# Column attention gathered into one step, and the gates of the differential heads kept by features

**Profile.** The page is one execution under the profiler, slowest core; times in us unless marked ns, Lnnn a source line. Parts: engine busy times, 40 slices in busy tenths (PEclk is TensorE's granted clock), DMA queues, the critical chain, the costliest instruction groups (busy, mean ns, idle before and its releaser), DMA issues. The chain is left out here.

```text
span 8614.3 us, 112394 instructions
## 1 busy us (share of the span) xinstructions
PE 6580.7 (76%) x38053; PEld 3398.6 (39%) x38053; DVE 4856.1 (56%) x11496; ACT 3514.4 (41%) x8218; POOL 1175.0 (14%) x1713
## 2 busy tenths in 40 slices
PE   4797876968678786778769786696876978677876
PEld 2243433434434443334434343343443434333443
DVE  2485644856367644666348564485635755367644
ACT  1164422735246342454325452364523625245342
POOL 0011101210022101121011110111101210012101
PEclk9898877978679787788778886798877978689787
DMA  1210012001020001200012001200103000020001
GB/s 49 55 30 1 16 33 67 16 12 25 13 68 16 15 21 33 55 8 16 21 38 59 1 16 33 67 16 1 30 19 67 16 15 21 23 66 9 16 21 35
DMA packets 239836, 245.28 MB, mean 28 GB/s; under 512 B 75228, under 2 KB 184096, under 8 KB 239040
## 3 DMA queue, kind: packets, MB, share of 16 engines
q1 hardware_dynamic: 229984, 221.70, 11.0%
q10 hardware_dynamic: 9216, 15.77, 0.7%
HBM read 158.74 MB, written 77.24 MB: 27 GB/s over the span
## 5 line engine op out<-in xcount | busy, mean ns | idle before, releaser
L833 DVE TENSOR_REDUCE partmax<-PS 114x1 f32<-114x342 f32 x5760 | 2617.5, 505 | 697.5 <-PE PS L707 552.2
L796 ACT ACTIVATE P<-PS 114x342 f32<-114x342 f32 x4192 | 1626.2, 460 | 1279.9 <-PE PS L727 877.6
L707 PE MATMUL PS<-k_pair,q_pair 96*114 96x342 bf16 (+1 forms) x1584 | 614.0, 431 | 353.4 <-PEq L52 202.8
L743 PE MATMUL PS<-P,vv 114*32 114x342 f32 x8384 | 821.8, 467 | 0.0
L796 ACT ACTIVATE gates<-PS 114x342 f32<-114x342 f32 x1424 | 553.3, 461 | 203.6 <-PE PS L727 173.7
L707 PE MATMUL PS<-FB 96*114 96x342 bf16 (+1 forms) x1584 | 539.4, 357 | 13.1 <-DVE partmax L833 11.8
L707 PEld LDWEIGHTS PS<-k_pair,q_pair 96*114 96x114 bf16 (+1 forms) x1584 | 245.2, 156 | 697.3 <-DVE partmax L833 328.6
L727 PE MATMUL PS<-q_pair,k_pair 99*114 99x342 bf16 (+1 forms) x1584 | 500.9, 326 | 0.0
L707 PE MATMUL PS<-tmp 96*114 96x342 bf16 (+1 forms) x1296 | 483.0, 412 | 16.7 <-DVE partmax L833 14.3
L727 PE MATMUL PS<-FB 99*114 99x342 bf16 (+1 forms) x1584 | 461.7, 323 | 8.2 <-ACT P L796 4.1
L727 PE MATMUL PS<-parts 99*114 99x342 bf16 (+1 forms) x1296 | 408.4, 318 | 61.3 <-ACT P L796 44.9
(11 more groups left out here) (477 smaller groups left out, 11418.5 us busy)
## 6 DMA issues: line engine op xcount, KB each, us to landing
P<-scr_w SPq DMA_DIRECT2D x384, 171.0 KB, 3.3
scr_qa<-parts SPq DMA_DIRECT2D x16, 384.8 KB, 5.7
scr_ka<-P SPq DMA_DIRECT2D x16, 384.8 KB, 6.5
scr_qa<-parts SPq DMA_DIRECT2D x24, 256.5 KB, 8.4
scr_ka<-P SPq DMA_DIRECT2D x24, 256.5 KB, 7.4
q_pair<-scr_qa SPq DMA_DIRECT2D x32, 192.4 KB, 3.9
tmp<-scr_qa SPq DMA_DIRECT2D x32, 192.4 KB, 5.4
scr_qa<-parts SPq DMA_DIRECT2D x8, 769.5 KB, 8.5
```

The source lines that it names most:

```text
L707: last = nc.tensor.matmul(o[:, 0:CW], q[0:rows_a, t // 3, PT * (t % 3):PT * (t % 3) + PT], chunk(k[0:rows_a], kc), start=True, stop=not (m ...
L743: last = nc.tensor.matmul(accumulator(s, u), vv[:, j, 32 * v:32 * v + 32], ring(m, u), start=(j == 0), stop=(j == n_keys(stages[s][1]) - 1))
L796: nc.scalar.activation(ring(m, u), PS[0:PT, n % 3, 0:CW], ACT.Exp).then_inc(raised, 1)
L833: nc.vector.tensor_reduce(part[:, s % 2, row_of(u), t % 3, kc:kc + 1], PS[0:PT, 3 + n % 3, 0:CW], AX.X, ALU.max).then_inc(taken, 1)
```

**Timings so far.**

| what | value |
|---|---|
| median of the runs | 8625.09 us |
| the profiled execution | 8615.87 us |
| its span | 8614.3 us, mean granted TensorE clock 0.81 |
| TensorE busy | 6580.7 us (76%) |
| VectorE busy | 4856.1 us (56%) |
| ScalarE busy | 3514.4 us (41%) |
| GpSimd busy | 1175.0 us (14%) |
| first element, 1122.2 to 1147.2 us (column attention ahead of its scores) | TensorE busy 12.67 of 25.00 us, granted clock 0.50 |
| last gate multiplication of the heads, L847 on VectorE | 8 times, 357 ns each |
| gate multiplications L683 on GpSimd | 88 times, 524 ns each |
| copy of the turned heads, L1505 on VectorE (128x342 out of PSUM) | 48 times, 515 ns each |
| a VectorE product with one operand in PSUM, L1020 (85x342) | 384 times, 507 ns each |

**Task.**

```python
def _L0_attn_ref(x, ...):                     # differential attention, 8 heads of 32
    ...
    out = jnp.einsum('bhij,bhjd->bhid', attn, v)
    mu = jnp.mean(out, axis=-1, keepdims=True)
    var = jnp.var(out, axis=-1, keepdims=True)
    out = (out - mu) * jax.lax.rsqrt(var + LN_EPS) * ln_gamma + ln_beta
    out = out * (1.0 - LAMBDA_INIT)
    out = out.transpose(0, 2, 1, 3).reshape(b, n, H * 2 * DH)
    gates = x @ Wg + bg
    out = out * jax.nn.sigmoid(gates)
    return out @ Wout + bout

def _L3_attn_ref(x, Wq, Wk, Wv):              # column attention
    q, k, v = x @ Wq.T, x @ Wk.T, x @ Wv.T
    mask = jnp.triu(jnp.ones((n, n), dtype=x.dtype), k=1)
    scale = jnp.asarray(1.0 / math.sqrt(d_k), dtype=x.dtype)
    s = (jnp.einsum('bnd,bmd->bnm', q, k) - (1.0 - mask) * 10000000000.0) * scale
    s = jax.nn.softmax(s, axis=1)
    return jnp.einsum('bnm,bmd->bnd', s, v)
...
h = h + _L0_attn_ref(_layernorm(h, axis=-1), ...)
...
h = h + _L3_attn_ref(_layernorm(h, axis=-1), ...)
```

**Patch.** Column attention becomes one step. Its norm, turn and products are written with the helpers that the erf experts use; the weights of queries and keys lie side by side, so one product gives both, queries in partitions 0 to 63 and keys in 64 to 127; VectorE copies the keys, ScalarE then the queries and the values, with the mask of the padded rows as the copy's scale; GpSimd clears the upper half of the feature buffer at the step's start. In the differential attention the gates are computed by features, in six products of 342 columns in place of nine of 256, and the multiplication by them moves from after the norm to the copy of the turned heads out of PSUM.

```diff
@@ -90,7 +90,7 @@
         for name, cols in (("cq", 64), ("ckv", 64), ("lq", 64), ("lqs", 64),
-                           ("lk", 64), ("lks", 64), ("lv", 64), ("lcv", 64), ("gWq", 64), ("gWk", 64), ("gWv", 64), ("fv", 32), ("fo", 64), ("router", 8)):
+                           ("lk", 64), ("lks", 64), ("lv", 64), ("lcv", 64), ("gWqk", 128), ("gWv", 64), ("fv", 32), ("fo", 64), ("router", 8)):
             W[name] = sb("w_" + name, [64, cols])
...
@@ -148,7 +148,7 @@
         mod_b2, mod_br, out_bias = of_late(8018, 1), of_late(8019, 1), of_late(8020, 1)
-        own_gates = of_late(5714, 256 * NT)[0:PT].rearrange("p (t n) -> p t n", n=256)
+        own_gates = of_late(5714, 2 * TP).rearrange("p (a n) -> p a n", n=TP)
         routing_rows = tmp[0:8 * NT, 0, 0:PT]
...
@@ -183,7 +183,7 @@
                  (W["lv"][:, :], A["L1_attn_Wv"]),
-                 (W["gWq"][:, :], A["L3_attn_WqT"]), (W["gWk"][:, :], A["L3_attn_WkT"]), (W["gWv"][:, :], A["L3_attn_WvT"]),
+                 (W["gWqk"][:, 0:64], A["L3_attn_WqT"]), (W["gWqk"][:, 64:128], A["L3_attn_WkT"]), (W["gWv"][:, :], A["L3_attn_WvT"]),
                  (W["fqk"][0:64, 0:64], A["L3_ffn_wqT"]), (W["fqk"][64:128, 0:64], A["L3_ffn_wqT_rotated"]),
...
@@ -680,7 +680,6 @@
                                 finish(nc.gpsimd.tensor_tensor(heads, heads, rows[1], ALU.add))
-                                finish(nc.gpsimd.tensor_tensor(heads, heads, rows[2], ALU.mult))
 
...
@@ -839,12 +838,11 @@
                     if normed_heads:
-                        dve.wait_ge(finished, 5 * (NS - 1) + 1)
+                        dve.wait_ge(finished, 4 * (NS - 1) + 1)
                         heads, rstd, *rows = normed_heads[1](NS - 1)
                         link(nc.vector.tensor_tensor(heads, heads, rstd, ALU.mult))
                         link(nc.vector.tensor_tensor(heads, heads, rows[0], ALU.mult))
                         link(nc.vector.tensor_tensor(heads, heads, rows[1], ALU.add))
-                        link(nc.vector.tensor_tensor(heads, heads, rows[2], ALU.mult))
 
...
@@ -1326,12 +1324,11 @@
                     pe.wait_ge(rest, 12)
-                    for j in range(5):
+                    for j in range(6):
                         if j >= 3:
                             pe.wait_ge(valued, j - 2)
-                        for t in range(2 * j, min(2 * j + 2, NT)):
-                            last = nc.tensor.matmul(PS[0:PT, (20 + j) % 8, 256 * (t % 2):256 * (t % 2) + 256], tile(xT, t), W["aWg"][:, :], start=True, stop=True)
-                        last.then_inc(product, 1)
+                        half, c = j % 2, j // 2
+                        nc.tensor.matmul(PS[:, (20 + j) % 8, 0:CW], W["aWg"][:, 128 * half:128 * half + 128], chunk(xT, c), start=True, stop=True).then_inc(product, 1)
 
...
@@ -1355,11 +1352,9 @@
                     load_keys(act, buffers, scr_ka, 96, False)
-                    for j in range(5):
-                        t0, t1 = 2 * j, min(2 * j + 2, NT)
+                    for j in range(6):
                         act.wait_ge(product, 18 + j)
-                        bank = PS[0:PT, (20 + j) % 8, 0:256 * (t1 - t0)].rearrange("p (t n) -> p t n", n=256)
-                        nc.scalar.activation(own_gates[:, t0:t1, :], bank, ACT.Sigmoid).then_inc(gated, 1)
+                        nc.scalar.activation(chunk(own_gates[:, j % 2, :], j // 2), PS[:, (20 + j) % 8, 0:CW], ACT.Sigmoid).then_inc(gated, 1)
 
...
@@ -1432,7 +1427,7 @@
                 gamma, beta = (row[:, :].unsqueeze(1).unsqueeze(1).to_broadcast([PT, 3, 2, 32]) for row in (ln_g, ln_b))
-                return of_stage(s), rstd, gamma, beta, own_gates[:, 3 * c:3 * c + 3, 64 * g:64 * g + 64].rearrange("p t (i n) -> p t i n", i=2)
+                return of_stage(s), rstd, gamma, beta
 
...
@@ -1502,7 +1497,8 @@
                         dve.wait_ge(turned, n + 1)
-                        nc.vector.tensor_copy(chunk(turned_heads[:, n % 2, :], n // 2), PS[:, n, 0:CW]).then_inc(copied, 1)
+                        gate = chunk(own_gates[:, n % 2, :], n // 2)
+                        nc.vector.tensor_tensor(chunk(turned_heads[:, n % 2, :], n // 2), PS[:, n, 0:CW], gate, ALU.mult).then_inc(copied, 1)
                     for c in range(NC):
...
@@ -2215,15 +2211,11 @@
 
-            normed()
-            x64 = xT[0:64]
-            q, k = FA[0:64, 0, :], FA[0:64, 1, :]
-            feature_products(2, lambda g, c: [(W[("gWq", "gWk")[g]][:, :], chunk(x64, c))], copy_chunk([q, k], 64), on="scalar", clear=[FA[64:128, :, :]])
             q, k = FA[:, 0, :], FA[:, 1, :]
-            token_products(64, lambda t: [(tile(x64, t), W["gWv"][:, :])],
-                           lambda t0, t1, tiles: nc.vector.tensor_copy(vv[:, t0:t1, 0:64], tiles))
-            mask_pad_values(vv[:, NT - 1, 0:64])
-            with step("scores", "maxed", "raised", "divided", "summed", "linked") as (block, scores, maxed, raised, divided, summed, linked):
+            with step("linked", "variance", "normed", "turned", "x_low", "cleared", "product", "q_taken", "k_taken", "valued",
+                      "scores", "maxed", "raised", "divided", "summed") as (
+                    block, linked, variance, normed, turned, x_low, cleared, product, q_taken, k_taken, valued,
+                    scores, maxed, raised, divided, summed):
                 def banks(j):
...
@@ -2232,7 +2224,18 @@
                 def _(pe):
+                    turn(pe, xn, normed, turned)
+                    for c in range(NC):
+                        low_landed(pe, c, x_low)
+                        nc.tensor.matmul(PS[:, 3 + c, 0:CW], W["gWqk"][:, :], chunk(xT[0:64], c), start=True, stop=True).then_inc(product, 1)
+                    for t in range(NT):
+                        last = nc.tensor.matmul(O(t), tile(xT[0:64], t), W["gWv"][:, :], start=True, stop=True)
+                        if t in (TPB - 1, NT - 1):
+                            last.then_inc(product, 1)
+
                     def weigh(j):
+                        if j == 0:
+                            pe.wait_ge(valued, 2)
                         pe.wait_ge(divided, j + 1)
...
@@ -2242,7 +2245,11 @@
                             pe.wait_ge(raised, j - 1)
+                        if j == 0:
+                            pe.wait_ge(cleared, 1)
+                        pe.wait_ge(k_taken, j // 3 + 1 if j != 1 else NC)
                         for c in range(nb):
+                            pe.wait_ge(q_taken, c + 1 if j == 0 else NC)
                             masked = j == 0 or c == nb - 1
...
@@ -2254,11 +2261,26 @@
 
+                @block.gpsimd
+                def _(pool):
+                    nc.gpsimd.memset(FA[64:128, :, :], 0.0).then_inc(cleared, 1)
+                    pool.wait_ge(cleared, 1)
+                    raise_variance(pool, variance)
+
                 @block.vector
                 def _(dve):
                     link = chain(dve, linked)
+                    normalise_chunks(dve, link, h[:, :, :], xn[:, :, :], variance, normed, True, 1e-5)
+                    take_low(dve, turned, x_low)
+                    for c in range(NC):
+                        dve.wait_ge(product, c + 1)
+                        nc.vector.tensor_copy(chunk(k[0:64], c), PS[64:128, 3 + c, 0:CW]).then_inc(k_taken, 1)
 
                     def divide(j):
+                        if j == 0:
+                            dve.wait_ge(valued, 1)
+                        elif j == NT - 1:
+                            dve.wait_ge(valued, 2)
                         dve.wait_ge(raised, j + 1)
...
@@ -2276,6 +2298,14 @@
                 def _(act):
+                    for c in range(NC):
+                        act.wait_ge(product, c + 1)
+                        act.wait_ge(k_taken, c + 1)
+                        nc.scalar.activation(chunk(q[0:64], c), PS[0:64, 3 + c, 0:CW], ACT.Copy).then_inc(q_taken, 1)
+                    act.wait_ge(product, NC + 1)
+                    nc.scalar.activation(vv[:, 0:TPB, 0:64], PS[0:PT, 6, :].rearrange("p (t d) -> p t d", d=D), ACT.Copy).then_inc(valued, 1)
+                    act.wait_ge(product, NC + 2)
+                    nc.scalar.activation(vv[:, NT - 1, 0:64], PS[0:PT, 7, 0:D], ACT.Copy, scale=real_row[:, :]).then_inc(valued, 1)
                     for j in range(NT):
```

**Effect.** Change in run time: -0.84%.

The changed kernel takes 8552.58 us (median of 4 runs, 8538.14 to 8559.75) against 8622.17 us before (4 runs, 8615.14 to 8633.97): a ratio of 0.9916, 95% interval 0.9899 to 0.9933, or about 70 us less. The prediction was 8538 us, with a range of 8515 to 8562.

The account below looks back on a forecast made before the run. The prediction took the core as bound by latency, not work, where the change acts. Column attention's earlier scores 80, clock 4 and gates 3 sum to 87 us: 8625 - 87 = 8538 us, range 8515 to 8562.

Parts of the forecast that it names:

- The main cause: Column attention's chain of five small barrier-closed steps, bound by latency, becomes shorter in one step: 80 us over eight elements.
- the earlier start of the scores: Column attention: scores start at about 1137.3 instead of 1147.3, 10.0 us per element, 80 us over eight.
- the first reduction to the first product, 7.7 us: Mixture of depths as model (721.76 to 729.48); applied to column attention, joined products start at about 1130.0.
- forecast 15.0: Column attention, from first reduction (1122.26) to first score product, forecast at about 1137.3.
- the term of plus 4 us: Column attention: TensorE idles less ahead of the scores, so its clock may rise earlier; 0.5 us per element allowed.
- The rival that the prediction named: Column attention left at clock 0.50 throughout: 15 us per element more, about 8660 us; chance of slower 0.02.
- the 3 us forecast: Differential attention's gates: VectorE's last multiplication goes, 0.4 us per element; the other gate changes save nothing.
- the gates' products and sigmoids: Differential attention: they lie in a stretch ended by DMA engines 97% busy, so fewer of them save nothing.
- VectorE's last multiplication: Differential attention: it goes, saving 0.4 us per element; the copy that becomes a multiplication costs about the same.
- the 87 us of the forecast: Whole kernel: total gain, 80 + 4 + 3 us, from 8625 to 8538 us.
- 84 of the 87 us: Column attention's share: 80 us for the earlier start of the scores and 4 us for the clock.

**Why the prediction was right, and what it missed.**

**The main cause was right, and the earlier start of the scores was sized rightly but for one wait.** The forecast was that column attention, put into one step, would reach its first score product 10.0 us earlier in each of the eight elements, because barriers go, queries and keys share a product, and the copies overlap. It does so 9.29 us earlier, 15.72 us after the first reduction in place of 25.01, which is 74.3 us over the eight elements of the profiled execution. With this part of the change alone the kernel took 8565.28 us against 8621.65, ratio 0.9933 (0.9916 to 0.9949): the single step of column attention gives some 56 of the 70 us by which the kernel became faster. With queries and keys in separate products again, the rest of the change kept, the scores started 3.60 us later and the kernel took 8588.2 us; so the joined product is 3.6 of the 9.29 us, and the barriers and the overlap, which no run separates, are the other 5.7.

**The missed 0.7 us is a wait for GpSimd.** The forecast took the time from the first reduction to the first product, 7.7 us, from the mixture of depths, a layer that is one step already and in which GpSimd does nothing until the norm's sums are there. Here GpSimd clears half the feature buffer at the step's start (1.80 us), and VectorE's scaling of the sums took 1.00 us in place of 0.17 and ended just after the clear. With the clear moved behind the copies of the turned features the scaling took 0.17 us, the first product came 7.72 us after the first reduction, and the scores 14.83 us after it, 0.2 us from the forecast 15.0. The Trainium skill, in "SBUF — State Buffer", section "Who interferes with whom", says that VectorE and GpSimd share one pair of ports under an exclusive lock, which a scaling such as this can need and a reduction never does. The trace agrees: the reduction that ran beside the clear took 0.76 us, as before, and only the scaling behind it waited; the addition that follows, 0.76 us too, started after the clear had ended and tells nothing.

**The clock went the other way.** The forecast allowed 0.5 us per element because TensorE idles less ahead of the scores and its clock might rise earlier; no row of the profile gave that figure. In five elements the granted clock did rise earlier, 3.0 to 3.4 us after the first score product where it was 4.0 to 5.5 before, and the stretch from the first score product to the first maximum shrank by 2.8 us over eight elements. Then it fell back, and in these five elements it stood at 0.50 for about 14 us; in the other three, and in six of the eight before, that took about 7 us, and in the other two before the clock had stayed at 1.00 for 17 us. From the first maximum to the next layer the same 156 matmul records took 50.97 us at a granted clock of 0.76 and 53.74 at 0.71 in the kernel before, 53.88 at 0.71 and 56.17 at 0.66 after; over eight elements that is 16.2 us more. So the term of plus 4 us was minus 13. The rival that the prediction named was a score step left at 0.50 throughout, at a price of 15 us per element; the step did not stay at the lower level but spent more time there, at 2.0 us per element. The size is not a fixed one: it was 13.2 us over eight elements with the column step alone, and 5.5 in the one execution with the clear moved. What sets it was not tried.

**The gates gave more than the 3 us forecast, and not by the mechanism forecast.** The steps themselves went as said: the copy that became a multiplication takes 0.51 us as the copy did, and the differential layer is as long as before (2660.4 and 2659.8 us), as forecast for the gates' products and sigmoids, since transfers were taken to end that head. The 3 us forecast for VectorE's last multiplication can't be seen in it: over the eight traces that layer takes 2656.5 to 2677.0 us. But with the gates alone changed the kernel took 8604.07 us against 8621.65 (ratio 0.9978, 0.9968 to 0.9988), and the whole change is 12.7 us quicker than the column step alone. In the traces the latent attention and the binary experts, which no line of the change touches, are some 15 us shorter: 931.0 us before and 930.7 with the column step alone, 916.0 with the gates alone, 916.7 with both, and 912.9 to 918.1 in all six kernels with the gates by features. VectorE, ScalarE and GpSimd are as busy there as before; TensorE's busy time for the same products falls from 730.7 to 718.2 us with the gates alone, so most of the 15 us is the granted clock (0.82 to 0.87 by element in place of 0.82 to 0.85). That these 15 us are the gain of the kernel's time is likely and not shown: the profiled execution with the gates alone took 8618.73 us, no less than the 8615.87 before, and gave them back in other layers. What moves the clock stays open. With one multiplication of VectorE put back the two layers took 915.4 us and the kernel 8605.84; with GpSimd's eleven multiplications per element put back as idle work, 918.1 us and 8602.57. Neither alone is the cause. Both together, the changed products and sigmoids of the gates, or their new place in memory, were not tried.

**The sum.** In the profiled executions: 74.3 + 2.8 - 16.2 = 60.9 us won in column attention, 14.4 in the latent attention and the binary experts, and 18.9 given back in the relative attention, the erf experts and the grouped block (5.5 + 3.7 + 9.7), which do the same work as before. Against the 87 us of the forecast the two executions differ by 56.1: 6 us are missing for GpSimd's clear, 17 for the clock and 19 for what the untouched layers gave back, the gates bring some 12 more than their 3, and 1 us lies ahead of the first layer. By the medians the gain is 70 us. That the time lies in the range of 8515 to 8562 us is in part luck: the column step alone, which carried 84 of the 87 us, left the kernel at 8565.28 us, and the gates' gain, whose mechanism the forecast did not have, brought it in.

**What to carry to other kernels.**

Small steps that each end in a barrier are worth joining: here five of them took 25.0 us up to the first score product and one takes 15.7, 3.6 us of the difference being a joined product, and a step of the same kernel that is already joined predicts the start of the chain to 0.1 us, if the other engines do the same in it. Look at what a third engine does beside the chain: a clear of 1.8 us on GpSimd, off the path by its semaphores, held VectorE for 0.83 us, and it held nothing up 8.5 us later, behind the copies. Do not bank a clock that may rise earlier, and do not read differences of a few microseconds in a layer that was not touched as effects of an edit, before the granted clock of the stretch has been compared.

**What the runs showed of the hardware.**

The same instructions of one stretch took between 49.7 and 56.3 us in these runs, as the granted clock was 0.76 to 0.66; 50.97 and 53.74 us stand in neighbouring elements of one execution. With the gates by features two layers that no line of the change touches were shorter by 1.6 to 2.3 us per element in all six traces, most of it at a higher granted clock; what carries the effect there was not found.

The length of a barrier depended on instructions that have nothing to do with it: the barrier inside the binary experts had GpSimd's signal 249 ns after the last arrival with eleven more GpSimd multiplications per element far ahead of it, and some 50 ns without them.
